# The passage from the graph layer to the FFN: statistics inside the last step, turning ahead of the last sources, two weight blocks advanced together, a third weight buffer

**Trace summary.** The page is one execution under the profiler, slowest core; times in us unless marked ns, Lnnn a source line. Parts: engine busy times, 40 slices in busy tenths (PEclk is TensorE's granted clock), DMA queues, the critical chain, the costliest instruction groups (busy, mean ns, idle before and its releaser), DMA issues.

```text
span 1190.4 us, 16813 instructions
## 1 busy us (share of the span) xinstructions
PE 1137.8 (96%) x5732; PEld 864.0 (73%) x5732; DVE 722.1 (61%) x1457; ACT 530.5 (45%) x1026; POOL 421.6 (35%) x394
## 2 busy tenths in 40 slices
PE   5899999999999899999999999996999999999997
PEld 3566556555444455577778777774999998999997
DVE  7788778756187677765683956737442356542222
ACT  8766667520067311354544534535443334543310
POOL 2133333462453011254344443662233322333331
PEclk9899999999999899999999999996899999999999
DMA  9100100243231300010000000000122221322235
GB/s 232 52 1 1 35 6 31 73 121 87 70 105 53 97 1 1 18 53 1 1 18 1 1 1 1 18 18 1 53 71 72 70 72 53 89 71 71 76 94 163
DMA packets 20516, 61.10 MB, mean 51 GB/s; under 512 B 2580, under 2 KB 6229, under 8 KB 20445
## 3 DMA queue, kind: packets, MB, share of 16 engines
q1 hardware_dynamic: 20445, 60.18, 17.5%
HBM read 55.06 MB, written 5.12 MB: 51 GB/s over the span
## 4 chain that ended last, share of the span: by engine, by line
PE 66%; issue 20%; POOL 6%; DVE 5%; ACT 2%; DMA 0%; POOLq 0%; DVEq 0%; SPq 0%; ACTq 0%
PE ps L1545 14%; PE ps L1517 13%; PE ps L1392 7%; PE ps L1438 6%; PE ps L1415 6%; PE ps L1326 5%; PE ps L1310 4%; POOL m_lo L521 3%; PE ps L1338 3%; PE ps L1345 3%; POOL w_lo L526 2%; PE ps L1429 2%; PE ps L1312 1%; PE ps L1299 1%; DVE arena_high L787 1%
## 5 line engine op out<-in xcount | busy, mean ns | idle before, releaser
L1545 PE MATMUL ps<-x_hi,w_hi 128*128 128x314 f32 (+1 forms) x768 | 240.3, 313 | 7.6 <-DVE x_lo L935 7.4
L1545 PE MATMUL ps<-x_hi,w_lo 128*128 128x314 f32 (+1 forms) x768 | 237.2, 309 | 0.0
L1545 PE MATMUL ps<-x_lo,w_hi 128*128 128x314 f32 (+1 forms) x768 | 237.1, 309 | 0.0
L526 POOL TENSOR_TENSOR w_lo<-w_raw,w_hi 128x1024 fp32r<-128x1024 f32 x48 | 115.0, 2397 | 241.2 <-ACT w_hi L1149 241.2
L521 POOL TENSOR_TENSOR m_lo<-m_scratch,m_hi 125x500 fp32r<-125x500 f32 (+1 forms) x120 | 132.3, 1112 | 159.3 <-ACT m_hi L1158 159.3
L1517 PE MATMUL ps<-g_hi,m_hi 125*125 125x512 f32 x400 | 159.9, 400 | 8.2 <-POOL m_lo L521 8.2
L1517 PE MATMUL ps<-g_lo,m_hi 125*125 125x512 f32 x400 | 158.1, 395 | 0.0
L1517 PE MATMUL ps<-g_hi,m_lo 125*125 125x512 f32 x400 | 157.8, 395 | 0.0
L1545 PEld LDWEIGHTS ps<-x_hi,w_hi 128*128 128x128 f32 x768 | 146.1, 190 | 10.8 <-DVE x_lo L935 5.5
L1545 PEld LDWEIGHTS ps<-x_lo,w_hi 128*128 128x128 f32 x768 | 146.7, 191 | 0.0
L1545 PEld LDWEIGHTS ps<-x_hi,w_lo 128*128 128x128 f32 x768 | 146.5, 191 | 0.0
(11 more groups left out here) (156 smaller groups left out, 1820.0 us busy)
## 6 DMA issues: line engine op xcount, KB each, us to landing
w_raw<-in_W_ffn SPq DMA_DIRECT2D x48, 512.0 KB, 3.6
arena_high<-in_x SPq DMA_DIRECT2D x10, 448.0 KB
arena_high<-in_rhs SPq DMA_DIRECT2D x8, 512.0 KB, 3.7
arena_low<-in_rhs SPq DMA_DIRECT2D x8, 512.0 KB, 3.7
arena_low<-in_x SPq DMA_DIRECT2D x1, 2240.0 KB
arena_low<-in_x SPq DMA_DIRECT2D x5, 448.0 KB
out_x<-arena_low SPq DMA_DIRECT2D x1, 2240.0 KB
arena_low<-in_W SPq DMA_DIRECT2D x1, 2048.0 KB, 8.5
```

The costliest lines, as they stand in the source:

```text
L526: pool.tensor_tensor(w_lo[b][:], w_raw[b][:], w_hi[b][:].bitcast(F32), ALU.subtract).then_inc(w_lo_set, 1)
L1545: last = pe.matmul(bank(2 * b + g, cn, 128), lhs[b][:, w], rhs_s[operand][:, k, c0:c0 + cn], start=(k == 0 and j == 0), stop=(k == KD - 1 ...
```

**Old kernel.**

- median of three runs: 1194.62 us (1190.11 to 1194.66)
- profiled execution, its own time: 1192.39 us
- its span in the trace: 1190.4 us
- TensorE busy: 1137.8 us, 96% of the span
- VectorE, ScalarE, GpSimd busy: 722.1, 530.5, 421.6 us
- TensorE busy from 810 to 835 us, in stretches of 5 us: 1.99, 3.21, 0.79, 3.44, 3.37 us
- granted clock of TensorE in the same stretches: 1.00, 0.54, 0.50, 0.50, 0.50
- granted clock from 835 to 840 and from 840 to 845 us: 0.57, 1.00
- last graph sums, from one matmul's start to the next: 0.23 us

**Reference program.**

```python
x = x + _L1_gnn_ref(_layernorm(x), W1, b1, Wg, bg, src, dst)     # 4 steps of message passing
x = x + _L1_ffn_ref(_layernorm(x)[None], W_r, W_k, W_v, mu_r, mu_k)[0]

# _L1_ffn_ref
x_prev = jnp.concatenate([jnp.zeros((B, 1, C), x.dtype), x[:, :-1, :]], axis=1)
xr = mu_r * x + (1.0 - mu_r) * x_prev
xk = mu_k * x + (1.0 - mu_k) * x_prev
r = jax.nn.sigmoid(jnp.einsum('btc,dc->btd', xr, W_r))
k = jnp.einsum('btc,dc->btd', xk, W_k)
out = r * jnp.einsum('btc,dc->btd', jnp.square(jax.nn.relu(k)), W_v)
```

**Change tried.**

- The statistics of tiles 0 to 4 are taken by VectorE inside the last graph step, at parts 20 to 23 and 27, after GpSimd has added tile 4's state at part 25 too. One ScalarE operation then takes the root for all five, ahead of the last part's split, and one reciprocal follows.
- TensorE turns the five tiles ahead of the last two sources of the last group, and not behind them.
- The new state of tiles 8 and 9 is formed between the second and the third slice of the mix.
- The first two blocks run together: for each slice k, both blocks and both groups, in PSUM banks 4 to 7 (12 matmuls a slice). Block 2 has a third buffer of split weights, filled during the mix; its split runs on GpSimd.
- The split of the first two weight blocks' high parts moves from the first graph step to the last, and several buffers lie elsewhere.

```diff
-HI_AT = {16: 0, 18: 1}
-LO_AT = {12: 0, 17: 1}
+HI_AT = {11: 0, 13: 1}
+LO_AT = {12: 0, 15: 1}
+VARIANCE_AT = {20: 0, 21: 1, 22: 2, 23: 3, 27: 4}
+STATE_AT = {16: 0, 17: 1, 18: 2, 19: 3, 25: 4}
+THIRD_AT = 5
...
+        def gate_bank(half, d, g, n):
+
+            return bank((4 if half == 0 and d < 2 else 0) + 2 * (d % 2) + g, n, 128)
+
+        def weights(half, d):
+
+            return 2 if (half, d) == (0, 2) else d % 2
...
-                if NT + RING < p <= NT + RING + 4:
-                    add_state(p - NT - RING - 1)
-            for t in range(4, NT):
+                if p in STATE_AT:
+                    add_state(STATE_AT[p])
+            for t in range(len(STATE_AT), NT):
                 add_state(t)
...
+            def half_variance(c):
+
+                s = 12 * (c % 2)
+                dve.wait_ge(x3_ready, c + 1)
+                dve.bn_stats(st[0:TN, s:s + 6], X[:, c, 0:HALF]).then_inc(ln_step, 1)
+                dve.bn_stats(st[0:TN, s + 6:s + 12], X[:, c, HALF:D]).then_inc(ln_step, 1)
+                ln_steps[0] += 2
+                dve.wait_ge(ln_step, ln_steps[0])
+                dve.bn_aggr(mv[0:TN, 2 * c:2 * c + 2], st[0:TN, s:s + 12]).then_inc(half_var, 1)
...
+                    if k == STEPS - 1 and p in VARIANCE_AT:
+                        half_variance(VARIANCE_AT[p])
...
+            def first_half_norms():
+                dve.wait_ge(half_std, 1)
+                dve.reciprocal(rstd[0:TN, 0:HT], std[0:TN, 0:HT]).then_inc(ln_step, 1)
+                ln_steps[0] += 1
+                dve.wait_ge(ln_step, ln_steps[0])
+                for c in range(HT):
+                    normalise(yl[place(c)], X[:, c, :], c)
...
             dve.wait_ge(m_set, NM)
-            for c in range(HT):
-                last_norm(c)
-            new_state(STEPS - 1, 2)
-            dve.wait_ge(slot_free, NM)
-            dve.wait_ge(lo_set, NM)
-            dve.memset(xl[:, :, 0:1], 0.0).then_inc(col_set, 1)
+            first_half_norms()
+            dve.wait_ge(slot_free, NM - LATE)
...
                 if m:
                     low_mix(m - 1)
+                if m == 1:
+                    new_state(STEPS - 1, 2)
...
-                    if first and p in HI_AT:
+                    if k == STEPS - 1 and p in HI_AT:
                         high_weights(HI_AT[p])
+                if k == STEPS - 1:
+                    act.wait_ge(half_var, HT)
+                    act.activation(std[0:TN, 0:HT], mv[0:TN, :].rearrange("p (c a) -> p c a", a=2)[:, :, 1], ACT.Sqrt,
+                                   bias=eps[0:TN, :]).then_inc(half_std, 1)
                 high_part(k, PARTS - 1, first)
...
             for c in range(HT):
-                root(3 * NT + c)
-            act.wait_ge(slot_free, NM)
-            act.wait_ge(lo_set, NM)
-            for c in range(HT):
                 half_copy(c)
+            act.wait_ge(slot_free, NM - LATE)
...
+                if m == THIRD_AT:
+                    high_weights(2)
...
+                    if half == 0 and d == 0:
+                        high_weights(3)
...
+                    if (k, g, s, d) == (STEPS - 1, 2, NT - LATE, 0):
+                        turn_first_half()
...
+            def turn_first_half():
+                pe.wait_ge(tanh_out, NM)
+                pe.wait_ge(g_out, STEPS * NT - LATE)
+                for c in range(HT):
+                    turn_half(c)
...
+            def first_blocks():
+
+                pe.wait_ge(w_lo_set, 2)
+                pe.wait_ge(half_copied, 2 * HT)
+                for k in range(KD):
+                    pe.wait_ge(x_lo_set, k + 1)
+                    w = slice(k * 128, (k + 1) * 128)
+                    for d in range(2):
+                        for g, (c0, cn) in enumerate(HGROUPS):
+                            for j, (lhs, rhs_s) in enumerate(((w_hi, x_hi), (w_hi, x_lo), (w_lo, x_hi))):
+                                last = pe.matmul(gate_bank(0, d, g, cn), lhs[d][:, w],
+                                                 rhs_s[OPERAND[0]][:, k, c0:c0 + cn],
+                                                 start=(k == 0 and j == 0), stop=(k == KD - 1 and j == 2))
+                            if k == KD - 1:
+                                last.then_inc(block_mm, 1)
...
-            pe.wait_ge(tanh_out, NM)
-            pe.wait_ge(g_out, STEPS * NT - 2)
-            for c in range(HT):
-                turn_half(c)
+            first_blocks()
```

More of the change, by code:

```diff
@@ L182, in build @@
         o_d = o_c + KD * H
-        o_diag = o_d + KD * D // 2
-        diag = [at((o_diag if t < KD else o_lo + RING * 4 * TN - KD * TN) + t * TN, TN) for t in range(NT)]
         hT = tiles(o_d, MB, N)
@@ L200, in build @@
         inv_row = at(o_f + 2 * D, D, 128)
+        diag = [at(o_f + 2 * D + t * TN, TN) for t in range(NT)]
         wg_row = [at(o_f + b * D, D) for b in range(2)]
@@ L233, in build @@
         o_mixed = aligned(o_xop[0] + 2 * KD * HP)
[L234 to L240, removed]
+        o_xl = o_lo + RING * 4 * TN
@@ new lines, in build @@
+        o_mixt = o_lo
+        o_prod = o_mixed + HP
+        mixed = [at(o, HP, 128) for o in (o_mixed, o_xl + KD * HP)]
+        prod = [at(o_prod + b * HN, HN, 128) for b in range(2)]
+        o_third = aligned(o_c + 4 * HN)
+        o_w = [aligned(o_prod + 2 * HN), aligned(o_f + 2 * D + 2 * HN - D), o_third + D]
+        w_hi = [own(f"w_hi{b}", o, [128, D]) for b, o in enumerate((o_f, o_f + D, o_third))]
+        w_lo = [own(f"w_lo{b}", o_w[b], [128, D]) for b in range(3)]
+        xl = tiles(o_xl, KD, HP, 128)
@@ L241, in build @@
+        gates = tiles(o_c, KD, HN, 128)
         mixt = [at(o_mixt + b * HN, HN, 128) for b in range(2)]
-        yl = [at(o_f, D), at(o_f + D, D)] + [at(NT * PADN + i * D, D) for i in range(HT - 2)]
+        yl = [at(NT * PADN + i * D, D) for i in range(HT)] + [at(aligned(o_mixt + 2 * HN), D)]
         turn_banks = [(6, 7), (2, 3), (4, 5)]
-        assert (HT - 2) * D <= NT * N // 2
+        assert HT * D <= NT * N // 2
         def place(c):
-            return c if c < HT else 0
+            return c if c < HT else HT
@@ L250, in banks_of @@
         def banks_of(c):
[L251 to L257, removed]
+            return turn_banks[c % 3 if c < HT else 0]
@@ new lines, in gate_bank @@
+        def gate_bank(half, d, g, n):
+            return bank((4 if half == 0 and d < 2 else 0) + 2 * (d % 2) + g, n, 128)
+        def weights(half, d):
+            return 2 if (half, d) == (0, 2) else d % 2
+        assert o_mixed + HP + 2 * HN <= o_w[0] and o_w[0] + D <= o_a
+        assert o_xop[1] + 2 * KD * HP <= SPLIT and aligned(o_mixt + 2 * HN) + D <= o_xl
+        assert o_third + 2 * D <= o_c + KD * HN <= o_mixt and o_xl + (KD + 1) * HP <= o_f
+        assert o_mixed + HP <= NT * PADN + NT * N // 2 + (NT - LATE) * H
@@ L259, in build @@
+        assert o_mixt + 2 * HN <= o_lo + (RING - LATE) * 4 * TN
+        assert o_f + 2 * D + NT * TN <= ARENA
+        assert o_w[1] + D <= ARENA
         ident = sb("ident", [128, 128])
@@ L264, in build @@
         st = sb("st", [128, 2 * 12])
-        mv = sb("mv", [128, 2 * 2])
-        std = sb("std", [128, 2])
-        rstd = sb("rstd", [128, 2])
+        mv = sb("mv", [128, 2 * HT])
+        std = sb("std", [128, HT])
+        rstd = sb("rstd", [128, HT])
         warm = sb("warm", [128, 1])
@@ L345, in build @@
         half_turned, half_copied, col_set = sem("half_turned"), sem("half_copied"), sem("col_set")
-        zero_col = sem("zero_col")
+        zero_col, half_var, half_std = sem("zero_col"), sem("half_var"), sem("half_std")
         w_hi_set, w_lo_set, block_mm = sem("w_hi_set"), sem("w_lo_set"), sem("block_mm")
@@ L522, in low_part, with low_weights @@
                                    m_hi[0:TN, p % RING, m].bitcast(F32), ALU.subtract).then_inc(lo_set, 1)
-            def low_weights(i, b):
+            def low_weights(i, raw, b):
                 pool.wait_ge(w_hi_set, i + 1)
-                pool.tensor_tensor(w_lo[b][:], w_raw[b][:], w_hi[b][:].bitcast(F32), ALU.subtract).then_inc(w_lo_set, 1)
+                pool.tensor_tensor(w_lo[b][:], w_raw[raw][:], w_hi[b][:].bitcast(F32),
+                                   ALU.subtract).then_inc(w_lo_set, 1)
             def add_state(t):
@@ L542, in _ @@
                 if p in LO_AT:
-                    low_weights(LO_AT[p], LO_AT[p])
-                if NT + RING < p <= NT + RING + 4:
-                    add_state(p - NT - RING - 1)
-            for t in range(4, NT):
+                    if LO_AT[p]:
+                        pool.wait_ge(a_row, STEPS * len(GROUPS))
+                    low_weights(LO_AT[p], LO_AT[p], LO_AT[p])
+                if p in STATE_AT:
+                    add_state(STATE_AT[p])
+            for t in range(len(STATE_AT), NT):
                 add_state(t)
-            with pool.Fori(2, HALVES * BLOCKS - 1, 2) as i:
+            for i in (2, 3):
+                low_weights(i, i % 2, weights(0, i))
```

(57 more changed lines are left out.)

**Outcome.** Faster: a run takes 1.0% less time than it did.

The changed kernel takes 1180.33 us (median of four runs, 1176.49 to 1183.70) against 1192.73 us for the kernel before (1190.11 to 1194.66): a ratio of 0.9898, 95% interval 0.9872 to 0.9924, about 12 us less. The profiled execution, the slowest of the four, took 1183.7 us, with a span of 1180.1 us against 1190.4 before.

What follows compares the result with a forecast made beforehand. Where the change acts, a serial chain and not TensorE was taken to bound the kernel; with normalising moved and slices paced by VectorE, both blocks end near 833 us, 15 us earlier: 1179 us, between 1174 and 1185.

Steps and rivals of the forecast that it cites:

- The normalising leaves the path: Ahead of the first two FFN blocks: normalising lies inside the last step; turning begins near 806.3 us, ends near 811.
- Doing two blocks per slice hides the mix: First two FFN blocks: 12 matmuls in about 1.74 us against VectorE's 1.69 us slice; both blocks done near 833 us.
- The clock returns soon if it falls: In the first two blocks: should the clock fall, TensorE soon runs without gaps and it returns before costing much.
- Mixes collide with GpSimd, 3 us: In the mix: 1.5 us each for mixes that collide with GpSimd's late state additions and with block 2's split.
- VectorE sets the pace, 1.69 us a slice, and the two new states add 1.4 us: From the first block matmul near 815.3 us: seven more slices take 11.8 us, the two new states add 1.4 us.
- The term that was mis-sized: Turning before the blocks: 40 transposes need about 4.7 us; copies end near 811.8 us, first block matmul near 815.3.
- The other side: Statistics and weight splits delay the last step, clock stays at half, late weights stop blocks 2 and 3: 1196 us.

**Why the prediction was right, and by how much its terms were off.**

The forecast was 1179 us (1174 to 1185) from a sum that takes 15 us out of one stretch; the kernel took 1180.33 us, 0.9898 of the kernel before (0.9872 to 0.9924). The mechanism was right. That the time is only 1.3 us off is in part luck: the 15 us were taken from 1194.62 us, the median of three runs, while 17 later runs of the kernel before have a median of 1192.69, and the drop itself is about 12 us.

**The main cause.** The gain lies in one stretch, from the end of the sums over the first eight of ten sources of the last graph group to the end of the first two FFN blocks. In it TensorE stood waiting for two serial chains of the other engines: the normalising of five tiles ahead of their turning, and the eight slices of the mix. Now the statistics and the root of the first lie in the last graph step, with the turning ahead of the last sums; and the mix runs beside twelve matmuls to a slice, where it had three. The stretch fell from 41.9 to 28.4 us, 13.5 us. Behind it nothing moved: from its end to the end of the span are 342.3 us before and 342.5 us after.

- *The normalising leaves the path* was right. From the start of the stretch to the last copy of the turned tiles 14.7 us became 6.4, since the statistics and the root are done beforehand and the last sums run while the copies and the mix go on. How much of this is the turning ahead of the last sums was not tried by itself; these sums are 2.8 us long, so it is at most that.
- *Doing two blocks per slice hides the mix* was right, and it is the larger part. Without it, statistics and turning moved alone, the kernel took 1189.82 us (0.9969 of before) and the stretch 38.4 us. With it alone, the chain left as it was, the kernel took 1184.94 us (0.9924) and the stretch 34.6 us. The single gains, 3.5 and 7.3 us, add up to 10.8 and not to 13.5. Moved alone, the early turning wins 8.3 us up to the first block matmul and gives 4.9 of them back in the two blocks (28.4 against 23.55 us): the new states of two tiles (1.4 us of VectorE) and GpSimd's work (3.5 us more of VectorE) then lie inside the mix, and with three matmuls to a slice TensorE follows VectorE all the way, 15.7 us from the first slice to the last instead of 11.0. The lower clock did not give them back: it stood at 0.50 over these slices in the kernel before too, and from the last slice on the two blocks took 12.7 us against 12.5. In the whole change the same delays of VectorE show as waits of 2.43 and 1.55 us, with the two blocks done in 18.4 us.
- *The clock returns soon if it falls* was not needed: the granted clock stayed at 1.00 (2.4 GHz) over waits of up to 2.43 us. The clock is a small part of the gain. In the kernel before, where it stood at 0.50 from 820 to 835 us, filling the idle time with matmuls that nobody reads brought it to 1.00 but for a dip between 825 and 830 us, and this won 1.8 us of the stretch (about 2.2, an estimate, without the delay that the filling itself caused); the kernel took 0.9982 (0.9970 to 0.9993) of the time before. With the order of the blocks changed alone, the clock stood at 0.50 for the first 21 matmuls, 0.27 us each and not 0.144, which cost about 2.6 us.
- *Mixes collide with GpSimd, 3 us* was right and a little small: with GpSimd's three operations in the mix cut to 8 columns, which leaves most of their work out, the stretch fell from 28.4 to 24.9 us, so they cost 3.5. The rows fit a VectorE that stands still and not one that slows down. GpSimd's split ran from 828.00 to 830.88 us; the mix that began at 828.72 ended at 831.54, 0.66 us after it, and a mix alone takes 0.87. In the trace before, too, a mix ended 0.66 us after a split (845.91 against 845.25), and in the trace after the low part beside the late additions ended 0.67 us after them (823.53 against 822.86). It goes the other way round as well: of the additions cut to 8 columns, one took 0.20 us, and one that began 0.16 us into a mix took 0.75 and ended 0.05 us after it (821.23 against 821.18). The Trainium skill, "SBUF — State Buffer", section "🔬 SBUF: two separate sides", says that a GpSimd operation that reads SBUF and a VectorE operation with two SBUF inputs contend for one port pair under an exclusive lock, in which the one that starts first holds it for the whole instruction and the other waits. These rows agree.
- *VectorE sets the pace, 1.69 us a slice, and the two new states add 1.4 us* came out only in sum. TensorE's own twelve matmuls, 1.73 us, are the longer of the two: behind the waits for the second and the sixth slice it ran without a gap. Eight slices of 1.73 us are 13.9 us; without GpSimd's work beside the mix the two blocks took 14.9, so the new states cost at most about 1.0 us and not 1.4.
- *The term that was mis-sized* is the turning: the forecast let 40 transposes run through in 4.7 us and put the first block matmul 9.0 us into the stretch; it came at 10.0. The forecast counted GpSimd's late additions (tiles 8 and 9) as a collision, but not those of tiles 5 to 7, which ran from 807.15 to 812.28 us, beside the five normalisings. These took 7.14 us, 1.43 each on average, where one alone had taken 0.81; the three additions took 5.13 us, where one alone takes 1.28. TensorE waited 0.61 us for the normalising in mid-turning, and the copies ended later. That the additions are what slowed it is read from the overlap, and was not tried. Overlap does not always cost that much: in the trace before, two normalisings beside such additions took 0.81 and 0.97 us.
- *The other side* (statistics and weight splits hold up the last step, late weights stop blocks 2 and 3) did not come. With all of that moved in and only the order of the blocks put back, the graph's sums up to the turning took 295.0 us, as before (512.2 to 807.20, and 511.2 to 806.25). Block 2's split was done at 830.88 us, 6.7 us before the block began. The third weight buffer was in every kernel with the changed blocks, so no run shows what it is worth.

The forecast end of the two blocks was near 833 us, and the trace has 837.62. Of these 4.6 us only 1.6 lie in the stretch, about 1.0 in the turning and 0.5 in the collisions; the other 3.0 had passed before it began (809.21 against 806.25 us). Of those, 1.8 were there when the graph steps began, and the rest came in the steps, where this execution's clock fell at three step boundaries. The kernel with only the blocks' order put back runs the same code up to there, without such a fall, and began the stretch at 807.20 us, so at least 2.0 of the 3.0 us vary between executions of the same code. The mean granted clock points the same way: 0.989 in the profiled execution, 0.992 to 0.993 in the other three of the changed kernel. Whether the change has a part in the rest stays open: the traces of two more kernels with the changed graph steps (GpSimd cut to 8 columns; the normalising chain as before) show falls at the same three places, the two traces with the old steps show none.

**What to carry to other kernels.**

When several engines prepare operands slice by slice and one consumes them, give the consumer as much work per slice as the preparation takes: here twelve matmuls of 0.144 us, 1.73 us, against 1.69 us for a slice. Moving a chain earlier pays only if what it uncovers is hidden as well: alone the early turning won 3.5 us, while with the wider slices it added 6.2 to what those won alone (34.6 to 28.4). Before filling another engine's slack, look at whom it stops: three GpSimd operations that seemed free cost 3.5 us through VectorE.

**What was not expected of the hardware.**

- A wait of TensorE for a low part of about 1.8 us at a graph step's boundary went with a clock of 1.00 in the trace before, and with 0.83 (from 670 to 680 us) and 0.88 (from 740 to 750 us) in the trace after, at the same place in the code. In the trace of the kernel with only the blocks' order put back, which has the after kernel's code there, the clock stayed at 1.00 in both stretches; in the trace with GpSimd cut to 8 columns, the same code again, it fell to 0.83 and 0.88. So a wait of the same length went with either level, and the length alone does not tell which.
- With 68 transposes as fillers in the kernel before, the clock stood at 1.00 until 824 us, 15 us in which TensorE did nothing but transposes (108 in all) and wait, 2.24 us at the longest; without them it had fallen between 814 and 816 us, in the wait of 4.55 us.
